# Attention with eight score buffers, the second quarter of every tile joined by accumulated transposes, half a row added by transfer

## The diff under test

There are eight pairs of score buffers instead of four, so a tile's buffer is named by its slot `s` (0 to 7) and loops run over two blocks. Transposes come four steps after the scores instead of three, and all later stages one step later. ScalarE takes both exponentials of the tile before, where it took the second map of the tile before and the first map of the newest. VectorE's two reciprocals move in the list and wait for older tiles. `DOUBLE` names all four tiles, so that the second 512 columns of each are joined by accumulated transposes, and the transfer adds the last 1024 columns only. `keep` has two copies.

```diff
-TURN, MEET, MET, LEAVE = 3, 5, 6, 7
+SLOTS_P = 2 * TPB
+TURN, MEET, MET, LEAVE = 4, 6, 7, 8
...
-DOUBLE = (1, 3)
+DOUBLE = (0, 1, 2, 3)
...
-def tile_of(i, t, back):
+def tile_of(i, s, back):
-    d, place = divmod(t - back, TPB)
+    d, place = divmod(s % TPB - back, TPB)
     if isinstance(i, int) and not 0 <= i + d < ITERS:
         return None
-    return i + d, place
+    return i + d, place, (s - back) % SLOTS_P
...
-        p = [[sb(f"p{m + 1}_{t}", [P, S]) for m in range(2)] for t in range(TPB)]
+        p = [[sb(f"p{m + 1}_{s}", [P, S]) for m in range(2)] for s in range(SLOTS_P)]
...
-        keep = sb("keep", [P, 2, 2])
+        keep = sb("keep", [P, 2, 2, 2])
...
-            with eng.Fori(2, ITERS) as i:
-                for t in range(TPB):
-                    step(i, t)
+            with eng.Fori(1, ITERS // 2) as r:
+                for s in range(SLOTS_P):
+                    step(r * 2 + s // TPB, s)
...
-            def step(i, t):
-                here, old, meets, met, left = (tile_of(i, t, b) for b in (0, TURN, MEET, MET, LEAVE))
+            def step(i, s):
+                t = s % TPB
+                here, old, meets, met, left = (tile_of(i, s, b) for b in (0, TURN, MEET, MET, LEAVE))
...
-                if t % 2 and meets:
+                if t % 2 == 0 and meets:
...
-                if t % 2 == 0 and met:
+                if t % 2 and met:
...
-                if t % 2 and left:
+                if t % 2 == 0 and left:
                     fold_o(left[0], left[1] // 2)
...
-            def step(i, t):
-                here, last, old, met = (tile_of(i, t, b) for b in (0, 1, TURN, MET))
+            def step(i, s):
+                last, old, met = (tile_of(i, s, b) for b in (1, TURN, MET))
+                if last:
+                    exp(*last, 0)
+                if old:
+                    read(old[0], old[1], 1)
                 if last:
                     exp(*last, 1)
                 if old:
-                    if (old[1], 0) in ACT_READS:
-                        read(*old, 0)
-                    read(*old, 1)
-                if here:
-                    exp(i, t, 0)
-                if old:
-                    read(*old, 2)
-                    read(*old, 3)
-                if t % 2 == 0 and met:
+                    read(old[0], old[1], 2)
+                    read(old[0], old[1], 3)
+                if s % 2 and met:
...
-                if n == 0 and (not isinstance(i, int) or i):
-                    dve.wait_ge(turned, (i * 4 + t) * 4 - 12)
+                if n == 0 and (not isinstance(i, int) or i >= 2):
+                    dve.wait_ge(turned, (i * 4 + t) * 4 - 28)
...
-            def step(i, t):
-                here, last, old, left = (tile_of(i, t, b) for b in (0, 1, TURN, LEAVE))
+            def step(i, s):
+                here, exped, whole, old, left = (tile_of(i, s, b) for b in (0, 2, 3, TURN, LEAVE))
                 if here:
-                    lift(i, t, 0)
-                if old and (old[1], 0) in DVE_READS:
+                    lift(*here, 0)
+                if exped:
+                    dve.wait_ge(expd, (exped[0] * 4 + exped[1]) * 2 + 2)
+                    dve.reciprocal(recip[:, exped[1]:exped[1] + 1], sums[:, exped[1], 1:2]).then_inc(recipd, 1)
+                if old:
...
                 if here:
-                    lift(i, t, 1)
-                if last:
-                    dve.wait_ge(expd, (last[0] * 4 + last[1]) * 2 + 2)
-                    lt = last[1]
-                    dve.reciprocal(recip[:, lt:lt + 1], sums[:, lt, 1:2]).then_inc(recipd, 1)
-                if here:
-                    lift(i, t, 2)
-                if t % 2 and left:
+                    lift(*here, 1)
+                    lift(*here, 2)
+                if s % 2 == 0 and left:
...
-                if t % 2 and old:
-                    j = old[1] // 2
-                    dve.wait_ge(expd, (old[0] * 4 + 2 * j + 1) * 2 + 2)
-                    if not isinstance(old[0], int) or old[0]:
-                        dve.wait_ge(o_ready, old[0] * 2 + j - 1)
-                    dve.reciprocal(keep[:, j, :], sums[:, 2 * j:2 * j + 2, 0]).then_inc(kept, 1)
+                if s % 2 and whole:
+                    j = whole[1] // 2
+                    dve.wait_ge(expd, (whole[0] * 4 + 2 * j + 1) * 2 + 2)
+                    if not isinstance(whole[0], int) or whole[0] >= 2:
+                        dve.wait_ge(o_ready, whole[0] * 2 + j - 3)
+                    dve.reciprocal(keep[:, whole[2] // TPB, j, :], sums[:, 2 * j:2 * j + 2, 0]).then_inc(kept, 1)
                 if here:
-                    lift(i, t, 3)
+                    lift(*here, 3)
```

More of the change, by code:

```diff
@@ L554, in run @@
         def run(eng, step):
-            for i in range(2):
-                for t in range(TPB):
-                    step(i, t)
-            with eng.Fori(2, ITERS) as i:
-                for t in range(TPB):
-                    step(i, t)
+            for s in range(SLOTS_P):
+                step(s // TPB, s)
+            with eng.Fori(1, ITERS // 2) as r:
+                for s in range(SLOTS_P):
+                    step(r * 2 + s // TPB, s)
             for n in range(LEAVE - 1):
-                step(ITERS + n // TPB, n % TPB)
+                step(ITERS + n // TPB, n)
         @block.sync
@@ L591, in loads @@
                                      vd[bass.ds(v_head, 1), :, :, :].rearrange("o p t d -> (o p) (t d)")).then_inc(v_in, 16)
-                    if t % 2:
+                    if t % 2 == 0:
                         done = tile_of(i, t, TPB + LEAVE)
@@ L619, in _ @@
             loads(HEADS - 1, 3)
-            for n in range(PAIRS - 5, PAIRS):
+            for n in range(PAIRS - 6, PAIRS):
                 results(n // 2, n % 2)
@@ L640, in half, with turn @@
                 last.then_inc(scores, 1)
-            def turn(i, t, n):
+            def turn(i, t, s, n):
                 if n == 0:
@@ L656, in turn @@
                     twice = n == 1 and t in DOUBLE
-                    last = pe.matmul(p_t[n % 2][:, c, :], p[t][0][:, at:at + P], ident[:, :], start=True, stop=not twice, is_transpose=True)
+                    last = pe.matmul(p_t[n % 2][:, c, :], p[s][0][:, at:at + P], ident[:, :], start=True, stop=not twice, is_transpose=True)
                     if twice:
-                        last = pe.matmul(p_t[n % 2][:, c, :], p[t][1][:, at:at + P], ident[:, :], start=False, stop=True,
+                        last = pe.matmul(p_t[n % 2][:, c, :], p[s][1][:, at:at + P], ident[:, :], start=False, stop=True,
                                          is_transpose=True)
@@ L720, in read, with exp @@
                    .then_inc(read_act, 1)
-            def exp(i, t, m):
+            def exp(i, t, s, m):
                 act.wait_ge(lifted, (i * 4 + t) * 4 + 2 * m + 2)
@@ L727, in exp @@
                     act.wait_ge(coefs, i * 8 - 8 + 2 * t + 4)
-                act.activation(p[t][m][:, :], p[t][m][:, :], ACT.Exp, bias=nmax[:, t, m:m + 1], scale=-1.0,
+                act.activation(p[s][m][:, :], p[s][m][:, :], ACT.Exp, bias=nmax[:, t, m:m + 1], scale=-1.0,
                                accum_out=sums[:, t, m:m + 1]).then_inc(expd, 1)
-            def step(i, t):
-                here, last, old, met = (tile_of(i, t, b) for b in (0, 1, TURN, MET))
+            def step(i, s):
[4 more added lines that the diff above has]
+                    read(old[0], old[1], 1)
                 if last:
@@ L752, in _, with lift @@
         def _(dve):
-            def lift(i, t, n):
+            def lift(i, t, s, n):
                 m = n // 2
                 dve.wait_ge(scores, i * 16 + 4 * t + n + 1)
-                if n == 0 and (not isinstance(i, int) or i):
-                    dve.wait_ge(turned, (i * 4 + t) * 4 - 12)
+                if n == 0 and (not isinstance(i, int) or i >= 2):
+                    dve.wait_ge(turned, (i * 4 + t) * 4 - 28)
                 if n % 2:
@@ L761, in lift @@
                 at = (n % 2) * HALF
-                dve.tensor_scalar(p[t][m][:, at:at + HALF], p_s[n % 2][:, :], -1.0, low[:, t, m:m + 1] if n % 2 else HUGE,
+                dve.tensor_scalar(p[s][m][:, at:at + HALF], p_s[n % 2][:, :], -1.0, low[:, t, m:m + 1] if n % 2 else HUGE,
                                   ALU.mult, ALU.min, accum_out=(nmax if n % 2 else low)[:, t, m:m + 1]).then_inc(lifted, 1)
-            def step(i, t):
-                here, last, old, left = (tile_of(i, t, b) for b in (0, 1, TURN, LEAVE))
+            def step(i, s):
+                here, exped, whole, old, left = (tile_of(i, s, b) for b in (0, 2, 3, TURN, LEAVE))
                 if here:
-                    lift(i, t, 0)
-                if old and (old[1], 0) in DVE_READS:
+                    lift(*here, 0)
[3 more added lines that the diff above has]
+                if old:
                     dve.wait_ge(turned, (old[0] * 4 + old[1]) * 4 + 1)
@@ L786, in step @@
```

(28 more changed lines are left out.)

## The computation

```python
q1, k1, q2, k2, v = (heads(xn @ w.T) for w in (...))        # B=2, H=16, S=2048, head size 32
attn1 = softmax(einsum('bhqd,bhkd->bhqk', q1, k1) / scale)
attn2 = softmax(einsum('bhqd,bhkd->bhqk', q2, k2) / scale)
out = einsum('bhqk,bhkd->bhqd', attn1 - lam * attn2, v)
...
x = x + out @ o_w.T + experts(xn)
```

## Baseline

| | |
|---|---|
| time, median of three | 4758.66 us |
| the profiled execution: its time / its span | 4758.52 us / 4756.9 us |
| PE busy | 4446.8 us, 93% of the span |
| DVE busy | 3443.7 us, 72% |
| ACT busy | 3290.7 us, 69% |
| POOL busy | 2620.1 us, 55% |
| the adding transfers' queue (q0), share of 16 DMA engines | 38.3% |
| adding transfers | 256 of 768 KB (6.0 us to landing), 256 of 512 KB (4.8 us) |

### Its profile

How to read it: one execution, slowest core, us unless ns; L and a number is a source line. 1 busy time by engine, 2 the same in 40 slices (tenths; PEclk the granted TensorE clock), 3 DMA queues, 4 the chain that set the end, 5 groups by cost and what they waited for, 6 DMA issues and landing times. The chain is left out here.

```text
span 4756.9 us, 112097 instructions
## 1 busy us (share of the span) xinstructions
PE 4446.8 (93%) x32592; PEld 3351.9 (70%) x32592; DVE 3443.7 (72%) x7046; ACT 3290.7 (69%) x4730; POOL 2620.1 (55%) x3291
## 2 busy tenths in 40 slices
PE   8999799999999999999999999999988999999998
PEld 6888566666666666666666666666668999997767
DVE  4434499999999999999999999999984322221115
ACT  3333499999999999999999999999983211111111
POOL 2222478888888888888888888888870000000110
PEclk9999899999999999999999999999999999998999
DMA  8655677787778778877887787788763000015968
GB/s 285 204 194 201 163 159 157 158 171 162 158 160 172 158 158 164 168 158 155 171 164 157 159 172 159 157 165 170 156 126 108 34 32 36 30 37 176 283 203 291
DMA packets 523056, 748.39 MB, mean 157 GB/s; under 512 B 133363, under 2 KB 341235, under 8 KB 520960
## 3 DMA queue, kind: packets, MB, share of 16 engines
q0 software_dynamic: 89984, 356.88, 38.3%
q1 hardware_dynamic: 411904, 365.73, 27.6%
q10 hardware_dynamic: 21120, 25.17, 1.6%
HBM read 281.50 MB, written 160.71 MB: 93 GB/s over the span
## 5 line engine op out<-in xcount | busy, mean ns | idle before, releaser
L728 ACT ACTIVATE attend_p<-attend_p,attend_nmax 128x2048 f32<-128x2048 f32 x1024 | 2065.1, 2017 | 130.6 <-DVE attend_p L762 129.3
L657 PE MATMUL attend_p_t<-attend_ident,attend_p 128*128 128x128 f32 x8192 | 1369.6, 279 | 206.5 <-ACT attend_aT L719 178.8
L657 PEld LDWEIGHTS attend_p_t<-attend_ident,attend_p 128*128 128x128 f32 x8192 | 954.2, 140 | 752.9 <-ACT attend_aT L719 373.8
L637 PE MATMUL attend_p_s<-attend_k,attend_q 128*128 (+1 forms) x4096 | 1458.7, 437 | 27.3 <-DMA attend_q<-qd 20.3
L762 DVE TENSOR_SCALAR_CACHE_REDUCE attend_p<-attend_p_s,attend_low 128x1024 f32<-128x1024 f32 x1024 | 1310.5, 1280 | 60.3 <-PE attend_p_s L637 47.1
L762 DVE TENSOR_SCALAR_CACHE_REDUCE attend_p<-attend_p_s 128x1024 f32<-128x1024 f32 x1024 | 1244.0, 1215 | 33.2 <-PE attend_p_s L637 33.1
L719 ACT ACTIVATE attend_aT<-attend_p_t 128x512 f32<-128x512 f32 x1536 | 866.4, 599 | 13.0 <-PE attend_p_t L657 9.6
L837 POOL TENSOR_TENSOR attend_p<-attend_p 128x512 f32<-128x512 f32 x512 | 808.2, 1579 | 0.0
L831 POOL TENSOR_SCALAR attend_p<-attend_p,attend_coef 128x1536 f32<-128x1536 f32 (+1 forms) x512 | 685.6, 1339 | 107.7 <-POOL attend_coef L826 107.7
L637 PEld LDWEIGHTS attend_p_s<-attend_k,attend_q 128*128 128x128 f32 x4096 | 623.0, 192 | 48.7 <-issue 34.6
L671 PE MATMUL attend_p_o<-attend_aT,attend_v 128*32 128x256 f32 x8192 | 548.9, 385 | 1.0 <-ACT attend_o_sb L746 1.0
(11 more groups left out here) (169 smaller groups left out, 6677.4 us busy)
## 6 DMA issues: line engine op xcount, KB each, us to landing
attend_p<-attend_p POOLq DMA_DIRECT2D x256, 768.0 KB, 6.0
attend_p<-attend_p POOLq DMA_DIRECT2D x256, 512.0 KB, 4.8
attend_k<-kd SPq DMA_DIRECT2D x256, 256.0 KB, 5.7
attend_q<-qd SPq DMA_DIRECT2D x2048, 32.0 KB, 4.0
qd<-project_both SPq DMA_DIRECT2D x64, 512.0 KB, 2.9
kd<-project_both SPq DMA_DIRECT2D x64, 512.0 KB, 2.8
experts_ewg<-in_wge SPq DMA_DIRECT2D x32, 704.0 KB, 6.7
experts_ewu<-in_wue SPq DMA_DIRECT2D x32, 704.0 KB, 8.1
```

What stands on the lines that cost most here:

```text
L637: last = pe.matmul(p_s[n % 2][:, c * 512:(c + 1) * 512], q[t][:, n // 2, :], k[:, bass.ds((i // BPB) % 2, 1), n // 2, at:at + 512].rearran ...
L657: last = pe.matmul(p_t[n % 2][:, c, :], p[t][0][:, at:at + P], ident[:, :], start=True, stop=not twice, is_transpose=True)
L728: act.activation(p[t][m][:, :], p[t][m][:, :], ACT.Exp, bias=nmax[:, t, m:m + 1], scale=-1.0, accum_out=sums[:, t, m:m + 1]).then_inc(expd, 1)
```

## On the chip

The edit saved 0.73% of the run time.

The changed kernel takes 4724.58 us (median of four runs, 4719.16 to 4727.45), beside 4758.9 us for the kernel before on the same chip (also four runs). The ratio is 0.9927, with a 95% interval of 0.9915 to 0.9938: 34 us, or 0.7%, faster. The profiled execution has a span of 4725.8 us at a granted clock of 0.987.

The account below looks back on a forecast made before the run. Three almost equally full engines waiting on each other bound the attention at 5.84 us a tile. Half the possible 97 us, about 46 us, less 6 us for the longer pipeline, gave 40 us: 4718 us, range 4655 to 4800 us.

Parts of the forecast that it names:

- No engine is the limit alone: they pass a wait round.: In the attention, VectorE and ScalarE are busy 963 and TensorE 930 of 1000 us, each waiting for another.
- The further step as a loosening of its own: The adding transfer before TensorE's transposes gets a step more to land, with less to carry; no size of its own.
- TensorE's added work, 0.22 us a tile: Four more transposes on TensorE for every second tile: 0.43 us for two tiles, 0.22 us a tile.
- the sum: Busy time a tile: 5.63 us for VectorE and ScalarE, 5.65 us for TensorE; with no waits, 97 us saved.
- Half of the 0.19 us lost to imperfect interlock: The three engines keep half the possible saving: 5.75 us a tile, a gain of about 46 us.
- The strongest way to the other side, 4870 us: TensorE's transpose-buffer wait, 0.35 us a tile, all stays: 6.06 us a tile; chance of slower by over 0.2%: 0.24.
- The longer pipeline, 6 us: One step, 6 us, given back for the longer attention pipeline, leaving a gain of 40 us.

## Looking back

### Why the prediction was right, and which of its terms were mis-sized

The main cause of the measured gain is ScalarE's new order: it takes both exponentials of the tile before, where it took the first map of the newest tile. With the exponentials put back in the old order, and the eight buffers, the further step before the transposes and the four doubled tiles kept, the kernel took 4826.6 us; with the new order it takes 4724.6 us, 102 us less. (A tile is doubled when TensorE joins its second 512 columns by accumulated transposes, in place of the adding transfer.) The order does this only with the rest of the change around it: alone in the kernel before it took 6128.9 us. The added transposes take part of the gain back: with only two tiles of four doubled, as before, the otherwise changed kernel took 4681.2 us, 43 us less than the change as made.

- **"No engine is the limit alone: they pass a wait round."** Right. Before, ScalarE idled 76.3 us in 2200 us for VectorE's half, and TensorE 131.0 us for ScalarE's reads, the copies that empty a transpose buffer. In the new order both waits are 0.0 us. With the old order put back they are 107.8 and 110.7 us. One late exponential delays the reads behind it in ScalarE's list, and these delay TensorE's next transposes.
- **The further step as a loosening of its own ("a step more to land, with less to carry").** This step failed. With the old order, the further step and the eight buffers changed nothing (4826.6 us, against 4828.3 us for the kernel before with four tiles doubled). The further step is what the new order needs: both exponentials end later, so GpSimd and its transfer start later. With the transposes put back to three steps the changed kernel took 4956.9 us (one run), 232 us more, and TensorE waited 176.3 us in 2200 us for GpSimd's addition. In the kernel before with the new order alone TensorE waited 361.5 us for the transfer and 139.6 us for the addition; part of its 6128.9 us was spent at a lower granted clock (a mean of 0.84 between 1500 and 2500 us).
- **TensorE's added work, 0.22 us a tile, which puts the busiest engine at 5.65 us a tile where it was at 5.63.** Mis-sized as a cost in time. In the sum the added transposes lift the floor by 0.02 us a tile, 10 us at most. They cost 43 us, 0.084 us a tile, in the new order, and 72 us, 0.14 us a tile, in the old, where part of the work fell into TensorE's wait before a transpose (148.2 us in 2200 us, 107.6 us with four tiles doubled). TensorE's busy time in the changed kernel, 0.983 x 5.78 = 5.68 us a tile, is near the 5.65, but this does not confirm the 0.22: with two tiles doubled it is 5.59 us. So of the rise from 5.43 us only 0.09 us came with the doubling, and 0.16 us with the rest of the change, which adds no matmul.
- **Half of the 0.19 us lost to imperfect interlock.** The size of the outcome was close (5.75 us predicted, 5.78 us measured), and equally full engines do wait for one another: in 2200 us ScalarE waits 46.4 us for transposes, VectorE 51.4 us for scores, TensorE 17.8 us for VectorE. But the half was a guess, and no fixed share of the idle time fits. With two tiles doubled, and TensorE less full by 0.22 us a tile as the prediction counts it, a tile takes 5.70 us, 0.07 us above the 5.63 us of work, ScalarE is busy 994.6 of 1000 us, and its wait for transposes is 4.3 us. How much is lost depends on the room that TensorE has left.
- **The strongest way to the other side, 4870 us, if TensorE's wait for ScalarE's reads stays.** It did not, since the order of the list does matter. The exponentials still stand between the same reads, but they no longer wait: moving the first map's exponential from the newest tile to the tile before took its dependence on the tile in work away. Where the old order was kept, the wait stayed (110.7 us) and the time was 4826.6 us, less than 4870 us because the transposes cost 0.14 and not 0.22 us a tile.
- **The longer pipeline, 6 us.** Not measured apart.

The total was 4718 us predicted and 4724.6 us measured, a gain of 40 us against one of 34 us. That closeness is in part luck, as two errors cancel. By the same rule of the half, without the added transposes, the sum would give 5.63 + 0.105 = 5.735 us a tile and a gain of 48 us, where 75 us were measured; and it charges the added transposes with the 8 us between 48 and 40, where they cost 43 us.

This is how the wait looks in the timeline of the changed kernel:

```profile
2010.84 0.53 PE L682 MATMUL attend_p_f<-attend_fold,attend_o_sb 128*128 128x32 f32 x4
...
2011.20 0.71 PE L637 MATMUL attend_p_s<-attend_k,attend_q 128*128 x2
...
2011.75 0.60 PE L657 MATMUL attend_p_t<-attend_ident,attend_p 128*128 128x128 f32 x4
2011.95 1.28 DVE L761 TENSOR_SCALAR_CACHE_REDUCE attend_p<-attend_p_s,attend_low 128x1024 f32<-128x1024 f32 x1 [0.22 <-PE attend_p_s L637]
2012.11 0.71 PE L637 MATMUL attend_p_s<-attend_k,attend_q 128*128 x2
2012.39 0.60 ACT L720 ACTIVATE attend_aT<-attend_p_t 128x512 f32<-128x512 f32 x1 [0.29 <-PE attend_p_t L657]
```

TensorE goes from fold to scores to transposes without an idle entry, and both VectorE (0.22 us, for the scores issued at 2011.20) and ScalarE (0.29 us, for the transposes issued at 2011.75) are waiting for it.

What stays open: whether fewer than eight pairs of buffers would do for four steps; how the distance between 6128.9 us (new order alone) and 4956.9 us (three steps with eight pairs) divides between buffers, size of transfer and granted clock; and whether one or three doubled tiles would do better than two.

### What to carry to other kernels

When three in-order engines are each about 95% busy (here 93 to 96%) and their waits point round in a circle, look for an instruction that needs a result of the step in work and stands ahead of work that others wait for; taking that instruction a step later in the pipeline, for a tile whose inputs are long there, can be worth more than taking work away (here 102 us, against 43 us for fewer transposes), but it makes all that follows it later, so the pipeline may have to be a step deeper first. Parts of a change that were joined for convenience should be timed apart: here one part gave 75 us and the other took 43 us of it back. Work that can go to TensorE or to the DMA engines can have a best split that neither end shows: here 4725 us with four tiles of four joined on TensorE, 4681 us with two, 4737 us with none (one and three were not tried).

### What the runs showed of the hardware that was not expected

- Larger adding transfers issued by GpSimd slow small loads issued by SyncE: from four doubled tiles to none, the DMA share in the stretch rose from 0.70 to 0.91, the 32 KB loads of q went from 3.4 to 4.6 us to landing, the 256 KB loads of k from 3.8 to 7.3 us. The share alone does not fix the time to landing: the loads of k took 4.7 us with two tiles doubled (share 0.82) and 5.7 us in the kernel before (0.81).
- The kernel with the new order alone, in which TensorE stood idle for up to 3.4 us at a time, ran at a mean granted clock of 0.84 in the stretch from 1500 to 2500 us, where all the others were granted 1.00. So part of its time is spent at the lower of the two levels (1.2 GHz for 2.4 GHz), and its 6129 us are not a measure of the waits alone. Its windows rows, for that stretch and for three of 2 us, in which the granted clock goes from 1.00 to 0.50 while TensorE is idle:

```profile
1500.00:2500.00 1000.00, 765.54 (x5152) 510.85 (x5150) 673.31 (x1292) 677.14 (x880) 553.82 (x707) 0.84 0.54 111
...
2000.00:2002.00 2.00, 1.11 (x6) 0.69 (x6) 1.92 (x5) 1.80 (x2) 1.12 (x4) 1.00 1.01 197
2002.00:2004.00 2.00, 0.00 (x0) 0.00 (x0) 1.05 (x2) 0.00 (x0) 2.00 (x3) 0.57 1.01 211
2004.00:2006.00 2.00, 1.73 (x6) 1.25 (x6) 0.00 (x0) 0.58 (x2) 1.88 (x2) 0.50 0.53 101
```

Its timeline has four transposes that take 0.65 us, and four that take 1.11 us right behind a wait of 2.69 us:

```profile
2000.47 0.65 PE L657 MATMUL attend_p_t<-attend_ident,attend_p 128*128 128x128 f32 x4 [1.09 <-POOL attend_p L835]
...
2004.27 1.11 PE L657 MATMUL attend_p_t<-attend_ident,attend_p 128*128 128x128 f32 x4 [2.69 <-DMA attend_p<-attend_p]
```
